# The order of products, scans and rotations on VectorE in a transformer layer with a phasor memory

**Trace summary.** How to read it: one execution, slowest core, us unless ns; L and a number is a source line. 1 busy time by engine, 2 the same in 40 slices (tenths; PEclk the granted TensorE clock), 3 DMA queues, 4 the chain that set the end, 5 groups by cost and what they waited for, 6 DMA issues and landing times. The chain is left out here.

```text
span 149.9 us, 1384 instructions; the slowest of 8 cores (146.5 to 149.9 us)
## 1 busy us (share of the span) xinstructions
PE 100.6 (67%) x434; PEld 59.6 (40%) x434; DVE 127.7 (85%) x172; ACT 84.9 (57%) x139; POOL 76.0 (51%) x52
## 2 busy tenths in 40 slices
PE   0280839785859809929859075096569979798692
PEld 0060512231214303514427064074448964246481
DVE  4346379999999999999999999999990956999982
ACT  3364924998677842843792490029802565885840
POOL 3834068935865965885677659754970340000000
PEclk9999995997768995986977969559857999999999
DMA  6855999600000000000000000000000000000003
GB/s 86 246 159 168 208 291 312 254 35 2 0 7 0 0 0 0 0 0 0 0 0 0 0 0 0 2 4 0 0 0 0 0 0 0 0 4 0 2 22 118
DMA packets 3159, 7.19 MB, mean 48 GB/s; under 512 B 720, under 2 KB 1488, under 8 KB 2768
## 3 DMA queue, kind: packets, MB, share of 16 engines
q1 hardware_dynamic: 2816, 6.45, 14.8%
q0 software_dynamic: 192, 0.52, 1.4%
q10 hardware_dynamic: 144, 0.13, 0.3%
HBM read 6.59 MB, written 0.52 MB: 47 GB/s over the span
## 5 line engine op out<-in xcount | busy, mean ns | idle before, releaser
L330 POOL TENSOR_TENSOR mem<-mem,prod 128x1024 f32<-128x1024 f32 (+1 forms) x9 | 28.4, 3162 | 15.5 <-DVE mem L879 15.5
L897 DVE SCALAR_TENSOR_TENSOR rot<-mem,smalls,key 128x1024 f32<-128x1024 f32 x8 | 27.6, 3456 | 0.0
L879 DVE TENSOR_TENSOR_SCAN mem<-prod 128x256 f32<-128x256 f32 x32 | 26.2, 877 | 0.0
L630 PE MATMUL o_ps<-out_w,rot 128*128 128x256 f32 x44 | 16.3, 532 | 12.6 <-POOL rot L337 9.6
L602 PE MATMUL uv_ps<-x_parts,value_w 128*128 128x512 f16 x48 | 16.7, 501 | 9.2 <-DVE prod L869 9.2
L337 POOL TENSOR_TENSOR rot<-rot 128x1024 f32<-128x1024 f32 x7 | 17.5, 2497 | 9.3 <-DVE rot L897 9.3
L630 PEld LDWEIGHTS o_ps<-out_w,rot 128*128 128x128 f32 x44 | 11.4, 272 | 16.7 <-POOL rot L337 10.2
L602 PE MATMUL uv_ps<-x_parts,key_w 128*128 128x512 f16 x48 | 15.2, 455 | 2.7 <-DVE x_parts L853 2.7
L630 PE MATMUL o_ps<-out_w,att 128*128 128x256 f32 x46 | 13.2, 433 | 1.4 <-DVE att L920 1.4
L602 PEld LDWEIGHTS uv_ps<-x_parts,value_w 128*128 128x128 f16 x48 | 5.5, 119 | 18.7 <-DVE prod L869 10.6
L378 ACT ACTIVATE rounded_rotor<-turn_ps 128x512 f32<-128x512 f32 x8 | 4.7, 592 | 13.2 <-PE turn_ps L567 13.2
(11 more groups left out here) (131 smaller groups left out, 210.6 us busy)
## 6 DMA issues: line engine op xcount, KB each, us to landing
rot<-w_key SPq DMA_DIRECT2D x2, 512.0 KB, 11.1
rot<-w_value SPq DMA_DIRECT2D x2, 512.0 KB, 6.1
hid<-w_up SPq DMA_DIRECT2D x1, 1024.0 KB, 10.4
hid<-w_down SPq DMA_DIRECT2D x1, 1024.0 KB, 12.7
out_w<-w_out SPq DMA_DIRECT2D x1, 1024.0 KB, 14.7
encoding<-shape_consts SPq DMA_DIRECT2D x1, 512.0 KB, 6.1
result<-h SPq DMA_DIRECT2D x4, 128.0 KB, 1.9
freq_in_rows<-freq_rows ACTq DMA_DIRECT2D x1, 129.0 KB, 2.4
```

Of the source, the lines that this page charges most:

```text
L330: pool.tensor_tensor(m[:, part, 1:T + 1:2], m[:, part, 0:T:2], q[:, part, 0:T:2], ALU.add).then_inc(filled, 1)
L630: return pe.matmul(o_ps[:, i, :], part[:, tokens_of_tile], out_w[:, j, :], start=start, stop=stop, skip_group_check=True)
L879: r = dve.tensor_tensor_scan(m[:, s, 2:T + 2:2], q[:, s, 0:T:2], q[:, s, 1:T:2], 0.0, ALU.add, ALU.add)
L897: dve.scalar_tensor_tensor(r[:, 2:4, :], m[:, 2:4, 1:T + 1], gate[:, j, 1:2], k[:, :, 1:T + 1], ALU.mult, ALU.mult).then_inc(post_ready, 1)
```

**Starting point.**

| what | value |
|---|---|
| time, median of 3 runs | 152.49 us (151.99 to 152.9) |
| profiled execution: its time, span of its slowest core | 152.03 us, 149.9 us |
| busy over the span: VectorE, TensorE, GpSimd, ScalarE | 85%, 67%, 51%, 57% |
| scans (L879), 32 instructions | 26.2 us, mean 877 ns |
| rotation with the key (L897), 8 | 27.6 us, mean 3456 ns |
| rotation with the rotor (L892), 8 | 11.4 us, mean 1423 ns |
| products (L867, L869), 8 each | 9.7 us each, mean 1208 and 1206 ns |
| fill (L330), 9 | 28.4 us, mean 3162 ns |
| one tile of the loop, 64.08 to 74.24 us | 10.16 us; busy VectorE 10.16, TensorE 7.76, GpSimd 7.13, ScalarE 5.37 us |

**Reference program.**

```python
h = emb[tokens] + sinusoidal_encoding
x = layernorm(h)
k_real, v = x @ Wk, x @ Wv                      # 512 x 1024 each
k = exp(1j * k_real * 10)
rotors = exp(1j * t * freqs)
def step(v, binder, probe):
    return real(cumsum(v * binder, time) * probe) / sqrt(t + 1)
out_pos = step(v, rotors, conj(rotors))
k_shifted = roll(k, 1, time); k_shifted[0] = 0
out_assoc = step(v, conj(k_shifted), k)
h = h + (out_pos * gate[0] + out_assoc * gate[1]) @ Wo
h = h + ffn(layernorm(h))                       # ternary weights, conv over time, silu
```

**Modification.** On VectorE the products of tile j+1 are put between the scans and the rotations of tile j, and the rotations of a tile follow in its own turn of the loop instead of in the next. On GpSimd the sums of a tile follow its own fill instead of the fill of the next tile. Operations and operands stay as they are.

```diff
             for j in range(CT):
                 fill(j)
-                if 0 < j < CT - 1:
-                    add_parts(j - 1)
-            add_pairs(CT - 2)
+                if j < CT - 2:
+                    add_parts(j)
+                if j == CT - 2:
+                    add_pairs(j)
...
             dve.wait_ge(small_in, 16)
+            products(0)
             for j in range(CT):
-                products(j)
                 scans(j)
+                if j + 1 < CT:
+                    products(j + 1)
                 if j == CT - 1:
...
-                if j > 0:
-                    rotate_back(j - 1)
-            rotate_back(CT - 1)
+                rotate_back(j)
```

**Outcome.** The kernel now needs 1.9% more time.

The changed kernel takes 155.19 us (median of 10 runs, 154.0 to 157.13), the kernel before 152.49 us: the ratio is 1.0193, 95% interval 1.0141 to 1.0244. It is slower by 1.9%, where 151.3 us was forecast.

What follows compares the result with a forecast made beforehand. VectorE was taken to set the pace in the tile loop. The last scans would end at about 102.7 us against 99.83, 2.9 later, with 4.0 less behind them: net 1.1 less, 151.3 us, range 147.8 to 154.6.

Steps and rivals of the forecast that it cites:

- the stalled rotations: VectorE's tile loop: one rotation per pair takes 3.84 us beside the GpSimd fill, about 2.6 us of every tile stalled.
- the end of the loop: Behind the last scans: only one tile's rotations and three sums remain, about 8.2 us instead of 12.24, 4.0 less.
- the forecast without a stall: VectorE's tile loop: with scans of 3.01 us and both rotations unstalled, a tile would take 8.35 us, against 10.16 before.
- the fill beside products: GpSimd's fill beside VectorE's products: products keep their pitch, both cost 3.0 us together, both rotations then 2.35 us unstalled.
- the size of the stall on the scans: VectorE's scans beside GpSimd sums: 1.35 us for the pair sum, 0.2 for the att sum, 1.55 a tile.
- four free scans: VectorE's scans in each tile: 3.01 us was taken as their length without a stall.
- 0.95 us of a GpSimd sum: GpSimd sums beside VectorE's scans: about 0.95 us of a sum costs nothing, the rest stalls a scan.
- The rival named in the prediction: Tile loop: pair and att sums stall the scans by 2.2 us a tile, near 155.9 us; slower had chance 0.28.

**Why the prediction was wrong.**

The prediction reckoned that the change would free the stalled rotations, that GpSimd's sums would then stall the scans by less than that, and that the end of the loop would get shorter: 1.1 us faster in all. The kernel became 2.7 us slower (155.19 against 152.49 us, ratio 1.0193).

**The main cause.** The change puts GpSimd's sums beside the scans, and they hold the scans by 2.6 us a tile, 2.0 more than before; with a wait of 0.7 us for the fill this takes back the 2.5 us won at the rotations. The products are the only work of VectorE in this loop that ran beside GpSimd with no loss. They take 2.3 us a tile, and GpSimd has a fill of 2.8, a pair sum of 2.35 and an att sum of 1.0 us. In the old order the pair sum lay beside the products (43.10 to 45.46 us, the products from 42.95 to 45.29):

```profile
42.95 1.21 DVE L867 TENSOR_TENSOR prod<-uv_ps,rotor 128x1024 f32<-128x1024 f32 x1
44.08 1.21 DVE L869 TENSOR_TENSOR prod<-uv_ps,key 128x1024 f32<-128x1024 f32 x1
```

The change gives that place to the fill, and the pair sum moves to the scans. Per tile the rotations get 2.53 us shorter and the scans 1.99 longer; the rotation now waits 0.69 us for the fill, and the products take 0.07 more: 0.2 us more in all, 10.38 against 10.16. With the sums of GpSimd cut to 16 columns in both kernels, the new order took 135.78 us and the old 146.41. A tile then took 7.79 us instead of 9.54, 1.75 less, where the forecast without a stall had 1.8 less. So the fill beside products is worth what was thought; the sums take it back, costing the new loop 18.4 us and the old one 4.5. Loop and its end together came out 1.5 us longer (5.97 more in the loop, 4.46 less behind it, within 0.1 us on all eight cores).

**What was right.** The rotations ran free at 1.28 us each, the fill beside products took 2.82 us, products and fill cost 3.0 us together, and behind the last scans 7.79 us remained (8.2 forecast, 12.24 before).

**The step that failed: the size of the stall on the scans.** It was reckoned as 3.01 us for four free scans, and 1.55 us of stall on top, since 0.95 us of a GpSimd sum seemed to be free. Measured are 2.43 us for free scans (2.42 and 2.44 us with the sums cut) and 2.6 us of stall: 5.04 us, not 4.56. Over the loop, from the first product to the end of the last scans, that made 79.3 us where the forecast came to 76.2 (102.7 less 26.45), and it turned the sign. The row behind the 3.01 us was not undisturbed. One scan of those four lasted 1268 ns:

```profile
L879 DVE TENSOR_TENSOR_SCAN mem<-prod x4: 657/660/1268, 35.1 to 37.4; 128x256 f32<-128x256 f32 x4
```

The first scan started at 35.07 us while the first fill ran to 35.79 (32.98 + 2.81). That group was taken as the measure of four free scans, and so an att sum of 0.99 us beside scans, which also gave about 3.0 us, seemed to cost nothing. In that group, too, one scan was long:

```profile
L879 DVE TENSOR_TENSOR_SCAN mem<-prod x4: 658/732/1144, 66.3 to 68.7; 128x256 f32<-128x256 f32 x4
```

Against 2.43 us this group lost 0.6, most of it to the att sum and a little to the pair sum, which ran to 66.60 us while the scans started at 66.34. The group beside the longer att sum of 1.53 us lost 1.15 (3.58 less 2.43) and not 0.57. In these rows nothing of a sum was free but what lay beside the scan already running.

The stall is a full wait, not a slower pace. After the change one scan of each four lasts 2.78 us, where a free one takes 0.66, and it ends behind the pair sum. The Trainium skill says so, in SBUF — State Buffer, section Who interferes with whom: a VectorE instruction with two inputs in SBUF contends with a GpSimd instruction that reads SBUF, and whichever issues first holds the shared ports for its whole length. The traces here agree for scans (2.78 us beside a pair sum of 2.68) and rotations (3.84 us beside a fill), and the products, which read the values from PSUM, kept 1.2 us beside either.

**The step that was missing: TensorE.** The forecast stopped at the last att sum on VectorE and took all behind it as unchanged. The last projection behind it took 1.84 us to the first statistics on six of eight cores before, and 3.42 to 4.40 us on all eight after. The new order finishes TensorE's work for the earlier tiles sooner (at 100.22 us instead of 104.52 on core 6) and leaves TensorE idle 9.9 us ahead of the last, and its granted clock falls to 1.2 GHz in that gap. With 34 idle matmuls, whose results go unused, put into the gap the clock stayed at 2.4 GHz, the stretch was 1.92 us, and the ratio to the kernel before fell from 1.0193 to 1.0059 (1.0020 to 1.0098). So the full clock gives back about 2.0 us. The two cores of the kernel before that took 3.40 and 3.74 us pay for the lower clock too, the slowest core among them, and no run gave the kernel before such matmuls. So only part of these 2.0 us was added by the change: an estimate is 1.2 us, the slowdown of 2.7 less the 1.5 that loop and end grew by on every core.

**The rival named in the prediction** put the slower outcome at 155.9 us, by sums that stall the scans by 2.2 us a tile, each waiting behind a running scan and holding up the next. That is what the trace shows: the pair sum starts beside the first scan and the second takes 2.78 us, the att sum starts beside the second and the third takes 1.15. The four scans took 5.04 us where this rival comes to 5.2. That its time came close is in part luck: it had loop and end 3.4 us longer where they grew by 1.5, and the clock, which it left out, added to that.

**Was it GpSimd's half of the change?** In the loop hardly: with VectorE in the new order and GpSimd in its old one the kernel took 153.65 us (ratio 1.0062, 1.0033 to 1.0092). There the sums hold the rotations instead, 4.95 us for two that take 2.4 when free, and loop and end together are still 1.1 us longer than before (76.83 and 9.84 us), against 1.5 with the whole change. Most of the difference in time lies behind them: the stretch to the first statistics took 1.85 to 3.88 us, less than with the whole change (3.42 to 4.40) on seven of eight cores.

**What to carry to other kernels.**

Where two engines block each other, count how much of one engine's work can run beside the other at no cost, and what already lies there; moving one operation into that place puts another out of it. Before a row is taken as the undisturbed length of a group, look at its instructions one by one: a single long one among equals is a wait recorded as work, and the other engine's timeline shows for what. And a stage that ends earlier on one engine can leave the next one idle: see what clock that one will have when its work comes.

**What the runs showed of the hardware.**

A stalled VectorE instruction shows as busy, not idle: the scans of the changed kernel have no idle time before them and 39.7 us of busy time, of which 32 free scans would take about 19.4 (8 groups of 2.43). So a busy share of 81% for VectorE holds some 20 us of waiting. The wait runs the other way too: the pair sum took 2.35 us beside products and 2.68 beside scans, and with GpSimd left in its old order the att sum, held behind a rotation, 1.59 us instead of 1.0.
